# Plain fp32 prefix matmuls, alternating norms and contiguous attention sums in an eight-core LRU and MoE layer

## The diff under test

The prefix takes the chunks and tables as they are, in plain fp32, one matmul for each product instead of three of fp32r, and the rounding and splitting of both is gone. ScalarE's first work is now the two sines. Loads of the input weights and of xT are cut in two parts each, and all projections are issued first, with one extra matmul behind them. The two halves' rotate_in stand together ahead of enter; enter itself is eight fused multiply-and-sum instructions on VectorE, reading both prefix sums from PSUM. The normalisations of xh, x1 and most of xh2 go to ScalarE (as scale and shift, the shift worked out on GpSimd); VectorE keeps two tiles of half 0's xh2. Scores, probabilities and values are laid out with the summed index innermost. The splits of the expert weights and of the expert input go from GpSimd to VectorE. The gates use Tanh in place of Exp and of GpSimd's power. The final norm goes by pairs of tiles. The extra matmuls ahead of the norms and qkv are removed; 15 fp32r ones stand ahead of the experts, whose queue order is new. The diff, cut to its core:

```diff
+        tableT = sb("tableT", P, NCH, 2, D)
...
-        vx = sb("vx", P, NS, NH * HD)
+        vx = sb("vx", P, NH * HD, NS)
         prod = sb("prod", P, ROW[NS], NH * HD)
-        scores = sb("scores", P, NS, NS, NH)
+        scores = sb("scores", P, NS, NH, NS)
...
+            o = values(s).rearrange("p (h d) t -> p h d t", d=HD)
...
-            sp.dma_start(win[:], win_d).then_inc(win_loaded, 16)
-            sp.dma_start(xT[:], xT_d).then_inc(xT_loaded, 16)
+            sp.dma_start(win[:, 0:2, :], win_d[:, 0:2, :]).then_inc(win_loaded, 16)
+            for q in range(2):
+                sp.dma_start(xT[:, q, :], xT_d[:, q, :]).then_inc(xT_loaded[q], 16)
             for j in range(NCH):
                 sp.dma_start(xprev[:, 0, j, :], xprev_d[0, j]).then_inc(xprev_loaded[0][j], 16)
+            sp.dma_start(win[:, 2:5, :], win_d[:, 2:5, :]).then_inc(wrest_loaded, 16)
...
+            def shift(rstd_sem, shift_sem, n, m, n_rs, q):
+                pool.wait_ge(rstd_sem, q + 1)
+                g.tensor_tensor(shifts[:, n, half(q)], minus_mean[:, m, half(q)], rs[:, n_rs, half(q)], ALU.mult).then_inc(shift_sem, 1)
...
+            sum_drive(0)
+            sum_drive(1)
             sum_xb()
-            for j in range(4):
-                split_xprev(1, j)
-            prefix_product(0)
-            sum_drive(0)
-            split_xprev(1, 4)
-            split_xprev(1, 5)
-            split_xprev(1, 6)
-            sum_drive(1)
-            prefix_product(1)
-            split_ew1()
             rstd_y(0)
             rstd_xh(0)
+            rstd_x1(0)
             rstd_y(1)
-            rstd_x1(0)
-            normalise_x1(0)
+            rstd_xh(1)
             qk_products(0)
-            rstd_xh(1)
             rstd_x1(1)
-            normalise_x1(1)
             pv_products(0)
             qk_products(1)
             rstd_xh2(0)
+            pv_products(1)
             sum_base(0)
-            split_l2(0)
-            pv_products(1)
             add_weighed(0, 0)
             add_weighed(0, 1)
             add_weighed(0, 2)
...
+            def enter_bias(q):
+                dve.wait_ge(drive_done, q + 1)
+                first = drive[:, q, :, :, 0]
+                link(v.tensor_tensor(first, first, gbias[:].unsqueeze(2).to_broadcast([P, 2, HALF]), ALU.add))
+
+
+            def enter(q):
                 dve.wait_ge(prefix_ps, q + 1)
                 dve.wait_ge(neg_ready, 1)
...
-
...
+                dve.wait_ge(wrest_loaded, 16)
                 for part in range(2):
...
+                    weights = win[:, 4 - part:6 - part, :]
+                    for s in range(HALF):
+                        first = drive[:, q, part, s, 0:1]
+                        last = v.tensor_tensor_reduce(spent[:, q, part, s].rearrange("p (m k) -> p m k", m=2), sums[q][:, :, P * s:P * s + P], weights,
+                                                      gamma, first, ALU.mult, ALU.add, first)
                 link(last)
...
+            def values_sum(q, s):
+                if s in POOL_S[q]:
+                    dve.wait_ge(pv_pool, sum(map(len, POOL_S[:q])) + POOL_S[q].index(s) + 1)
+                else:
+                    dve.wait_ge(pv_dve, q + 1)
+                v.tensor_reduce(att[:, q, cols(s)], values(s), AX.X, ALU.add).then_inc(att_done, 1)
...
+            def split_l2(q):
+                for pair, bk in ((1, bank[q][3]), (0, bank[q][2])):
+                    if pair:
+                        dve.wait_ge(l2_ps, 2 * q + 2)
+                    else:
+                        dve.wait_ge(l2_high_done, 2 * q + 1)
+                    c = slice(2 * P * pair, 2 * P * pair + 2 * P)
+                    v.tensor_scalar(l2T[:, q, c], bk[:, 0:2 * P], vec("l2w"), vec("l2b"), ALU.mult, ALU.add).then_inc(l2T_done, 1)
+                dve.wait_ge(l2T_done, 2 * q + 2)
+                dve.wait_ge(l2_high_done, 2 * q + 2)
+                v.tensor_tensor(l2_low[:, q, :], l2T[:, q, :], l2_high[:, q, :].bitcast(F32), ALU.subtract).then_inc(l2_low_done, 1)
...
+                link(v.tensor_scalar(one_less, half_tanh, -1.0, 1.0, ALU.mult, ALU.add))
+                link(v.reciprocal(one_less, one_less))
+                link(v.scalar_tensor_tensor(pr, half_tanh, 1.0, one_less, ALU.add, ALU.mult))
...
-            split_table(0)
             next_tables(2, 2)
-            split_table(1)
-            split_table(2)
             next_tables(4, 3)
-            split_table(3)
-            rotate_in(0, (0,))
-            split_table(4)
-            rotate_in(0, (1, 2))
-            split_table(5)
-            rotate_in(0, (3,))
-            split_table(6)
             prefix_bias()
-            enter_products(0)
+            mixer_biases()
+            rotate_in(0)
+            rotate_in(1)
+            enter_bias(0)
             enter(0)
             scan(0)
-            mixer_biases()
-            rotate_in(1)
-            enter_products(1)
+            enter_bias(1)
+            split_ew1()
             enter(1)
             scan(1)
-            stats_y(0)
-            centre_y(0)
-            add_y(0)
-            stats_z(0)
-            stats_y(1)
-            normalise_xh(0)
-            centre_y(1)
-            add_y(1)
-            stats_z(1)
+            for q in range(2):
+                stats_y(q)
+                centre_y(q)
+                add_y(q)
+                stats_z(q)
             scores_products(0)
             scores_sums(0, 0)
             scores_sums(0, 1)
             scores_pool_sum(0, 0)
             scores_pool_sum(0, 1)
             scores_shift(0)
-            normalise_xh(1)
             softmax(0)
             values_products(0)
-            values_sums(0)
+            for s in (2, 3, 0, 1):
+                values_sum(0, s)
             scores_products(1)
             scores_sums(1, 0)
+            scores_pool_sum(1, 0)
             residual(0)
-            scores_pool_sum(1, 0)
-            normalise_xh2(0)
             scores_pool_sum(1, 1)
             scores_pool_sum(1, 2)
+            normalise_xh2()
             scores_shift(1)
+            split_l2(0)
+            softmax(1)
             top_logit(0)
-            softmax(1)
             values_products(1)
             gate(0)
-            values_sums(1)
+            for s in (7, 4, 5, 6):
+                values_sum(1, s)
             residual(1)
-            normalise_xh2(1)
             accumulate(0, 4)
             accumulate(0, 5)
+            split_l2(1)
+            accumulate(0, 6)
             top_logit(1)
-            accumulate(0, 6)
             gate(1)
             accumulate_last(0)
             normalise_out(0)
...
+            def normalise(dst, src, n_rs, n_shift, n):
+                return a.activation(dst, src, ACT.Identity, bias=shifts[:, n_shift, n:n + 1], scale=rs[:, n_rs, n:n + 1])
...
-            for j in range(NCH - 1):
-                round_xprev(0, j)
-
             act.wait_ge(angles_done, 1)
             a.activation(angles[:, 0, :], angles[:, 0, :], ACT.Sin, scale=0.5)
             a.activation(angles[:, 1, :], angles[:, 1, :], ACT.Sin, bias=quarter[:], scale=0.5).then_inc(sine_done, 1)
-            round_xprev(0, NCH - 1)
...
             preload(2, ACT.Exp)
+            normalise_xh(0)
             evac_ln(0)
             evac_qkv(0)
+            normalise_xh(1)
             exp_scores(0)
             evac_ln(1)
+            normalise_x1(0)
             evac_qkv(1)
             evac_att(0)
+            normalise_x1(1)
+            normalise_xh2(0)
             evac_l2(0)
             exp_scores(1)
-            exp_gates(0)
             preload(3, ACT.Gelu_apprx_tanh)
             gelu_expert(0, 0)
+            tanh_gates(0)
             gelu_expert(0, 1)
...
-                    lh, ll = tableT_high[:, j, part, :], tableT_low[:, j, part, :]
-                    t.matmul(bank[q][part][:], lh, xp_low[:, j, :], start=(j == 0), stop=False)
-                    t.matmul(bank[q][part][:], ll, xp_high[:, j, :], start=False, stop=False)
-                    last = t.matmul(bank[q][part][:], lh, xp_high[:, j, :], start=False, stop=(j == NCH - 1))
-                last.then_inc(chunk_used if j < NCH - 1 else prefix_ps, 1)
+                    last = t.matmul(bank[q][part], tableT[:, j, part, :], xprev[:, q, j, :], start=(j == 0), stop=(j == NCH - 1))
+                if j == NCH - 1:
+                    last.then_inc(prefix_ps, 1)
...
+            def keep_warm(times):
+                pe.wait_ge(ew1_high_done, 1)
+                for n in range(times):
+                    t.matmul(bank[0][0], ew1_high[:, 0, 0:P], ew1_high[:, 0:2, :], start=True, stop=True)
...
+            project_in(1, 1)
+            for n in range(1):
+                t.matmul(bank[0][0], win[:, 0, :], xT[:, 1, :], start=True, stop=True)
             pe.wait_ge(ident_ready, 1)
-            keep_warm(0, 0, 2)
             transpose_table(0)
             transpose_table(1)
             for j in range(NCH):
                 prefix(0, j)
```

(124 more changed lines are left out.)

325 lines of the change are left out of this document (127 added, 198 removed).

## What the kernel has to compute

```python
u = jnp.einsum('btd,edh->ebth', x, W_in) + b_in[:, None, None, :]
lam = jnp.exp(jax.lax.complex(-nu, theta))
uc = jax.lax.complex(gamma * in_r, gamma * in_i)
_, h = jax.lax.associative_scan(combine, (lam broadcast, uc), axis=1)   # h_t = lam * h_(t-1) + uc_t
out = (h.real @ W_mid[0] + b_mid[0]) - (h.imag @ W_mid[1] + b_mid[1]) + o
y = jax.nn.gelu(out @ w1_w + w1_b, approximate=False)
y = y @ w2_w + w2_b + out
x = _layernorm(x + layernorm(y) * ln_g + ln_b)
# attention over axis 0 (the 8 sequences) at each position, 16 heads of 8, 4 kv heads, causal
ln1_out = _layernorm(x); q, k, v = split(ln1_out @ qkv_weight.T)
attn = softmax(causal(q @ k * scale)) @ v
hidden_after_attn = x + attn @ proj_weight.T
x2 = _layernorm(hidden_after_attn)
gate = jax.nn.softmax(x2 @ router_weight.T); top_probs, top_idx = jax.lax.top_k(gate, 2)
h_mid = jax.nn.gelu(x2 @ moe_w1[e]); expert_out = h_mid @ moe_w2[e]     # all 8 experts
x = _layernorm(x + hidden_after_attn + sum_e weights[e] * expert_out[e])
```

## The kernel as it stood

| | |
|---|---|
| time, median of 3 runs | 176.86 us (176.84 to 176.94) |
| span of the profiled execution, slowest core (2) | 176.3 us |
| spans of all cores | 172.3 to 176.3 us |
| busy: PE, DVE, ACT, POOL | 127.8, 127.0, 61.1, 87.9 us |
| chain by engine | DVE 26%, PE 25%, issue 19%, POOL 13%, DMA 7%, ACT 5% |
| mean granted TensorE clock of core 2 | 0.881 |

### Profiler output for the unedited kernel

How to read it: one execution, slowest core, us unless ns; L and a number is a source line. 1 busy time by engine, 2 the same in 40 slices (tenths; PEclk the granted TensorE clock), 3 DMA queues, 4 the chain that set the end, 5 groups by cost and what they waited for, 6 DMA issues and landing times.

```text
span 176.3 us, 1977 instructions; the slowest of 8 cores (172.3 to 176.3 us)
## 1 busy us (share of the span) xinstructions
PE 127.8 (73%) x612; PEld 94.4 (54%) x612; DVE 127.0 (72%) x348; ACT 61.1 (35%) x127; POOL 87.9 (50%) x78
## 2 busy tenths in 40 slices
PE   0292129699989606885937958998796999999940
PEld 0140017487755403254325625797695988998940
DVE  3860895989999899959999799999376339402282
ACT  3017322358103100253124004728554416755300
POOL 5009962547900970229995962395163590732002
PEclk9999557999999965799975696599999999999995
DMA  5769994000000000000000000000000000100001
GB/s 53 233 269 402 340 293 178 0 0 0 0 4 0 4 0 0 0 0 2 0 4 0 0 0 0 0 0 0 4 0 0 2 0 4 52 7 4 0 0 60
DMA packets 3754, 8.43 MB, mean 48 GB/s; under 512 B 416, under 2 KB 1184, under 8 KB 3488
## 3 DMA queue, kind: packets, MB, share of 16 engines
q1 hardware_dynamic: 3744, 8.31, 14.5%
HBM read 7.78 MB, written 0.52 MB: 47 GB/s over the span
## 4 chain that ended last, share of the span: by engine, by line
DVE 26%; PE 25%; issue 19%; POOL 13%; DMA 7%; ACT 5%; SPq 2%; POOLq 1%; DVEq 0%; ACTq 0%
PE bank L1107 7%; DMA xprev<-xprev_dram 7%; POOL prod L227 4%; PE bank L1020 4%; POOL xp_low L285 3%; DVE xprev L598 3%; DVE xprev L660 2%; PE bank L1058 2%; PE bank L1092 2%; DVE scores L616 2%; DVE gsum L542 2%; PE bank L1094 2%; PE bank L1093 2%; PE bank L1045 2%; SPq L242 1%
## 5 line engine op out<-in xcount | busy, mean ns | idle before, releaser
L1107 PEld LDWEIGHTS bank<-ew,xprev 128*128 128x128 f32 x256 | 30.7, 192 | 1.1
L1107 PE MATMUL bank<-ew,xprev 128*128 128x128 f32 x256 | 30.8, 275 | 0.0
L285 POOL TENSOR_TENSOR xp_low<-xprev,xp_high 128x512 fp32r<-128x512 f32 x14 | 18.4, 1336 | 20.0 <-ACT xp_high L829 19.9
L300 POOL TENSOR_TENSOR rs<-var_eps,minus_half 128x4 f32<-128x4 f32 x10 | 10.1, 1016 | 30.0 <-DVE var_eps L572 29.9
L898 ACT ACTIVATE xprev<-bank 128x512 f32<-128x512 f32 x32 | 18.3, 612 | 11.8 <-PE bank L1094 11.2
L706 DVE SCALAR_TENSOR_TENSOR z<-bank,gates,z 128x128 f32<-128x128 f32 x32 | 9.1, 344 | 18.0 <-PE bank L1107 18.0
L1092 PE MATMUL bank<-xp_high,xp_low 128*128 128x512 f32 x32 | 15.3, 479 | 0.5 <-ACT xprev L898 0.5
L328 POOL TENSOR_TENSOR z<-z,post 128x512 f32<-128x512 f32 x8 | 10.2, 1273 | 10.7 <-ACT post L890 10.7
L1123 PE MATMUL bank<-xT,ident 128*128 128x512 f32 x26 | 13.6, 659 | 0.0
L1004 PE MATMUL bank<-xp_low,tableT_high 128*128 128x512 f32 x28 | 13.3, 474 | 0.1
L1093 PE MATMUL bank<-xp_high,ew_high 128*128 128x512 f32 x32 | 13.3, 415 | 0.0
(11 more groups left out here) (170 smaller groups left out, 287.1 us busy)
## 6 DMA issues: line engine op xcount, KB each, us to landing
xprev<-xprev_dram SPq DMA_DIRECT2D x14, 256.0 KB, 12.2
ew<-ew_dram SPq DMA_DIRECT2D x2, 1024.0 KB, 13.6
xT<-xT_dram SPq DMA_DIRECT2D x1, 512.0 KB, 6.1
x_in<-x_dram SPq DMA_DIRECT2D x1, 512.0 KB, 13.1
out<-z SPq DMA_DIRECT2D x4, 128.0 KB, 1.9
mixw<-mixw_dram SPq DMA_DIRECT2D x1, 384.0 KB, 12.6
win<-win_dram SPq DMA_DIRECT2D x1, 320.0 KB, 4.5
attw<-attw_dram SPq DMA_DIRECT2D x1, 164.0 KB, 12.1
```

Of the source, the lines that this page charges most:

```text
L285: g.tensor_tensor(xp_low[:, j, :], xprev[:, q, j, :], xp_high[:, j, :].bitcast(F32), ALU.subtract).then_inc(xp_low_done, 1)
L1107: last = t.matmul(moe_bank(q, e, n)[:, cols(n)], hT[:, q, e % 2, f, cols(n)], ew2[:, e, f, :], start=(f == 0), stop=(f == NF - 1))
```

## Expected

VectorE and its feeders bound the end until about 134 us, then TensorE's experts and a tail. Gains of 20 us by the second scan, 2 to 3 mixing, about 5 less 2 attention; some 28 in all: 148 us, range 142 to 157.

## On the chip

The edit saved 16.0% of the run time.

The changed kernel takes 148.94 us (median of five runs, the lowest 147.94) against 176.86 us before, measured 176.80 to 177.01 beside it. The ratio is 0.8396 with a 95% interval of 0.8368 to 0.8424: 28 us less.

The account below looks back on a forecast made before the run.

Parts of the forecast that it names:

- Nothing waits for splits any more: Prefix: 28 plain fp32 products cost TensorE 24 us instead of 19, without waits for splits; second prefix ends near 41 us.
- Tables 6 to 8 us sooner, since ScalarE's sines come first: Start: VectorE stood still 6.32 us for sines behind ScalarE's rounding of late chunks; without them tables begin 6 to 8 us sooner.
- Eight fused multiply-and-sum instructions of perhaps 0.4 us, in place of a chain with 3.4 us in two small instructions: After the second prefix: eight fused sums replace products, reductions and two 4-column instructions that held the chain for 3.40 us.
- The second scan ends near 50 instead of 70 us: End of the front part: the second scan should end near 50 us instead of 70, 20 us gained.
- Mixing at the full clock adds 2 to 3 us: Mixing, behind the second scan: running at the full clock adds 2 to 3 us to the gain.
- Attention 3 us net, half 1's transposes 26 earlier: Attention: perhaps 5 us off VectorE's path, splits and Tanh gates give back about 2; half 1's transposes near 108 us.
- The remaining experts need the same TensorE time: Experts behind half 1's transposes: TensorE time unchanged; its own path ends almost together, so part of the last gains is lost.
- The low clock through the prefix: Slower case: prefix passes 0.85 us apart make 48 us, fused sums over 1.5 us each; about 182 us; slower 0.03.

## Review

### Why the prediction was right in its total and wrong in parts

The forecast was 148 us, the time 148.94. The total is right, but not every step was, and the errors made up for one another, which is luck. The forecast's own steps (20 us to the second scan, 2 to 3 in the mixing, 3 net in the attention, nothing in the experts behind it) add up to 25 or 26 us, not to its 28; the two more have no step.

**The main cause of the result** is that the fp32r split of the prefix is gone (each operand cut into a rounded high part and a remainder, with three matmuls for each product), and what that split cost was VectorE's time, not TensorE's. Of the 28 us gained, the part up to the second scan alone gives 19 to 20 (157.3 us with only that front changed). With the split alone put back into the changed kernel it takes 162.6 us, 14 to 15 more. There TensorE ends the second prefix only 2.4 us later, but VectorE starts its next work on it 14.7 us later. GpSimd's subtractions hold VectorE: a one-column instruction takes 1.0 to 1.35 us instead of 0.15 to 0.22, and the 14 instructions of the prefix bias 11.2 us instead of 2.3. VectorE's own part, the subtractions for seven tables, is 2.9 us of it. Seven unused GpSimd subtractions alone cost 7 to 10 us; memsets of the same place and of longer duration about 1. The Trainium skill, page "SBUF — State Buffer", section "Who interferes with whom", says that a VectorE instruction with two SBUF inputs contends with a GpSimd instruction that reads SBUF, and not with one that only writes it; the traces agree (a one-column instruction with two SBUF inputs: 1.10 us beside subtractions, 0.16 us beside memsets). The other pieces of the front (loads cut in parts, projections first, rotations together) were not tried alone; if the trials add up, the split, the late sines and the old sums leave some 2 us at most for them.

**"Nothing waits for splits any more"** was right in effect (the second prefix, the sums over the earlier chunks for the second half, ended at 41.9 us, forecast near 41) and wrong in reason. The forecast set 24 us of plain fp32 passes against 19 us of fp32r ones and saw the split as something TensorE waits for. It had no term for GpSimd holding VectorE, although the profile before had the sign: instructions on one to four columns of over 1 us.

**Tables 6 to 8 us sooner, since ScalarE's sines come first**: the first table came 7.9 us sooner. But the sines' place in the order alone is worth less: with them made to wait for half 0's last chunk of inputs, and nothing else changed, they came 2.1 to 4.3 us later, depending on the core, and the kernel took 151.4 us, 2.5 more. That the rest of the old wait of 6.3 us was the rounding of the chunks, which stood ahead of them in ScalarE's order, is read from the diff and not shown by a run.

**Eight fused multiply-and-sum instructions of perhaps 0.4 us, in place of a chain with 3.4 us in two small instructions**: each takes 0.47 us and the second half's enter, the step from the prefix sums to the scan's input, went from 8.8 to 3.9. Yet with the old form put back it takes 5.0 and the kernel is only 1 to 2 us slower. The 3.4 us were not a property of those instructions; they took 0.48 where no GpSimd work stood beside them, and what stood beside them before, the GpSimd split of the expert weights, most likely held them.

**The second scan ends near 50 instead of 70 us**: 50.7, 19.8 earlier. Right.

**Mixing at the full clock adds 2 to 3 us**: 0.7 (from the scan's end to half 1's statistics 7.3 us before, 6.6 after). Mis-sized: the eight mixing passes took 3.6 us instead of 6.3, but TensorE began them 2.2 us after their first input was there, with half 0's MLP still ahead of them.

**Attention 3 us net, half 1's transposes 26 earlier**: what these transposes read was ready 25.7 us earlier (108.4 instead of 134.1), so mixing and attention together gave 5.9 us, near the 5 to 6 of the forecast, with the attention's part larger and the mixing's smaller than said. The transposes themselves came only 23.7 earlier: TensorE reached them 2 us late, having waited 1.02 us for an expert's Gelu that stood behind half 1's normalisation in ScalarE's order. The forecast had said that TensorE's own path ends almost together with VectorE's and that part of the gain is lost there. The sums did get shorter (half 1's four from 6.2 to 3.8 us), but a product of 1024 columns beside GpSimd's went from 1.2 to 2.2 and 2.7 us. I did not separate these parts of the attention.

**"The remaining experts need the same TensorE time"** failed, in the favourable direction. From half 1's transposes to the last expert it was 35.4 us before and 30.4 after, 5.0 less, since the new queue order has one output and two inputs of experts already done ahead of those transposes; at 1.78 us an output and 1.38 an input that is 4.5 us. TensorE can do them there because half 0 is ready for the experts 3.2 us sooner still than the scan explains, and because the first output came 6.4 us after half 0's transposes instead of 9.4 (6.4 to 7.1 on all cores, 8.6 to 9.9 before). The clock is the smaller part of that: on a core of the old kernel whose first expert passes stood 0.23 us apart (granted clock 1.00) it was still 8.6 us, and on a core of the new one where they stood 0.42 apart (0.64) it was 7.1. On that old core TensorE ran the routing and two filling passes first, so the first expert pass came 3.6 us after the transposes (2.3 now), and it then waited 1.87 us for ScalarE's Gelu. With only the front changed, half 1's transposes came 3.2 us later than now on the same core, the last expert 8.2 us later: so 5 of the 8.4 us that the edits behind the second scan add are this gain, and the rest is half 0 being ready 3.2 us sooner. Which of its edits counts most, the filling passes, the queue order or the softmax, I did not try. The tail gave 0.6 us. So the forecast had 26 us to half 1's transposes and 2 behind them; it was 23.7 and 5.6.

**The low clock through the prefix**, named as the strongest way to a slower kernel, did not come: on the slowest core the granted clock was 0.5 to 0.6 of the full one only from 14.8 to 18.5 us, where the first four passes took 3.06 us instead of 1.88, and the full one from there to 59 us. With the seven unused subtractions, where TensorE paused for 6.3 us before the prefix, the first four passes took 3.62 us.

### What to carry to other kernels

Where VectorE runs a chain of small instructions, look at what GpSimd reads at that time: a one-column instruction of over 1 us where its like takes 0.16 is a sign that it is held, and work moved off GpSimd, or dropped, can be worth more than the engine's own busy time suggests. A cheaper matmul form is to be priced with the work that prepares its operands, on all engines. And where the last engine runs a fixed queue, count what stands in it behind the late input: a piece moved ahead of it is a gain of full size as long as the engine would otherwise wait.

### What the runs showed of the hardware that I had not expected

Seven subtractions on GpSimd whose results are unused lengthened the kernel by 7 to 10 us; 11 us of memsets by about 1. A held VectorE instruction lasts up to about as long as GpSimd's own: one-column instructions 1.0 to 1.35 us beside subtractions of 1.3, one of 128 columns 2.31 beside a product of 2.38, a scan 4.15 instead of 1.22 beside a subtraction of 4.53. Not every one is held: beside the same subtractions, one of 258 columns between two held ones took its usual 0.42 us. Beside memsets (0.53 us each) some instructions with one tensor input were held for up to 0.4 us.

After a pause of TensorE of 6.3 us four passes took 3.62 us instead of 1.88, at a granted clock of 0.50. The experts' first passes differ from core to core within one execution. In the new kernel they came 0.23 us apart on the slowest core, with a pause of 1.02 us ahead of half 0's transposes, and 0.42 apart on core 0, with one of 3.78 us and a granted clock of 0.64 from 79.2 to 84.0 us; there the eleven filling passes ahead had run at the full clock (1.00), in 2.77 us instead of 4.22, and so ended earlier. In the old kernel it was 0.42 on the slowest core, behind a pause of 2.15 us (granted clock 0.50 from 109.6 to 113.8 us), and 0.23 on core 0, with none (1.00).
